# Closing the nodes of a two-layer graph network in steps inside the second layer's loop

## The edit

`finish_nodes` is no longer called after the fast path of layer 1. `convolve` gets the same arithmetic as a generator, `finish`, with one short stretch per turn of two steps: group g starts after turn 22 + 14 g, and the last group runs alone after the loop. Loads of `x1` and stores of `out` take place per group. The bias `b_lin` is now added by a one-row matmul instead of by GpSimd. Filters have two PSUM buffers instead of four, which makes room for `ps_n`. VectorE copies the first ids before anything else in layer 1, and `aggT` is cleared in four parts between the first products. The sets and the step that hold nothing but padding are skipped: 806 sets and 403 steps are left. Layer 0 also tests whether the nodes rise at least as fast along the edges as the new order needs; if they did not, the general path would be taken.

```diff
+PAD_SETS = (EDGES_P - N_EDGES) // (UNIT * P)
+REAL_SETS = SETS - PAD_SETS
+REAL_STEPS = -(-N_EDGES // (P * TS))
+LINE1_RISE, LINE1_LAG = 31.0, 132.0
+FINISH_AT, FINISH_TURNS = 22, 14
...
-            for n in range(SETS):
+            for n in range(REAL_SETS):
...
-        ps_f = [psum(f"ps_f{j}") for j in range(4)]
+        ps_f = [psum(f"ps_f{j}") for j in range(2)]
+        ps_n = ctx.enter_context(nc.psum_tensor("co_ps_n", [P, 2 * UNIT, P], FP32))
...
+        GROUPS = (NODE_STEPS - 2)
+        AFTER = FINISH_AT + GROUPS * FINISH_TURNS
+        TURNS = (REAL_STEPS + 1) // 2
...
+        def turns(engine, turn, finish):
+
+            with engine.Fori(1, FINISH_AT) as it:
+                turn(it, False, False)
+            with engine.Fori(0, GROUPS) as g:
+                step = finish(g, g * (2 * FINISH_TURNS) + 2 * FINISH_AT)
+                for i in range(FINISH_TURNS):
+                    turn(g * FINISH_TURNS + (FINISH_AT + i), False, False)
+                    next(step, None)
+                for _ in step:
+                    pass
+            step = finish(GROUPS, GROUPS * (2 * FINISH_TURNS) + 2 * FINISH_AT)
+            for it in range(AFTER, TURNS):
+                turn(it, False, it == TURNS - 1)
+                next(step, None)
+            for _ in step:
+                pass
...
# SyncE
+            def finish(g, steps):
+                sp.wait_ge(dve_finished, g * 5 + 1)
+                sp.dma_start(xs[:], node_rows(x1, g, D)).then_inc(x1_in, 16)
+                yield
...
# VectorE
+            take(0, 0)
+            take(1, 1)
             nc.vector.memset(w1_half[0][:], 0.0)
...
-            nc.vector.memset(aggT[:], 0.0).then_inc(added, 1)
...
+            def clear(part):
+
+                cols = slice(part * (NODES_P // 4), (part + 1) * (NODES_P // 4))
+                last = nc.vector.memset(aggT[:, cols], 0.0)
...
+                    if first and j < 3:
+                        clear(j + 1)
...
+            def finish(g, steps):
+                yield
+                yield
+                yield
+                dve.wait_ge(pe_finished, g * 2 + 2)
+                dve.wait_ge(x1_in, g * 16 + 16)
+                dve.wait_ge(act_finished, g * 3 + 1)
+                for b in BANKS:
+                    last = nc.vector.tensor_tensor(y[:, b], ps_n[:, b], xs[:, b], ALU.add)
+                last.then_inc(dve_finished, 1)
+                yield
+                dve.wait_ge(dve_finished, g * 5 + 2)
+                for b in range(NB):
+                    last = nc.vector.bn_stats(stats[:, b], y[:, b])
+                last.then_inc(dve_finished, 1)
+                yield
+                dve.wait_ge(dve_finished, g * 5 + 3)
+                dve.sem_inc(c["gates_passed"], 1)
+                for b in range(NB):
+                    last = nc.vector.bn_aggr(mv[:, b], stats[:, b])
+                last.then_inc(dve_finished, 1)
+                yield
+                yield
+                dve.wait_ge(act_finished, g * 3 + 2)
+                nc.vector.reciprocal(rstd[:], std[:]).then_inc(dve_finished, 1)
...
# TensorE
-                reached(pe, msg_ready, n - 3)
+                reached(pe, msg_ready, n - 1)
...
+            def finish(g, steps):
+                pe.wait_ge(out_weights_in, 64)
+                pe.wait_ge(added, steps + 1)
+                pe.wait_ge(dve_finished, g * 5 + 1)
+                for b in BANKS:
+                    last = nc.tensor.matmul(ps_n[:, b, :].rearrange("p b c -> p (b c)"), wo[:],
+                                            aggT[:, bass.ds(g * (NB * P) + b.start * P, (b.stop - b.start) * P)],
+                                            start=True, stop=True)
+                last.then_inc(pe_finished, 1)
+                yield
+                yield
+                pe.wait_ge(act_finished, g * 3 + 1)
+                for b in range(NB):
+                    nc.tensor.matmul(ps_n[:, b, :], ones_row[:], bl_row[:], start=True, stop=False)
+                    last = nc.tensor.matmul(ps_n[:, b, :], hidT[:, b], wl[:], start=False, stop=True)
+                last.then_inc(pe_finished, 1)
+                yield
...
# ScalarE
+            def finish(g, steps):
+                yield
+                act.wait_ge(pe_finished, g * 2 + 1)
+                for b in BANKS:
+                    last = nc.scalar.activation(hidT[:, b], ps_n[:, b], ACT.Tanh, bias=bo[:, 0:1])
+                last.then_inc(act_finished, 1)
+                yield
...
+                act.wait_ge(dve_finished, g * 5 + 4)
+                nc.scalar.activation(std[:], mv[:, :, 1], ACT.Sqrt, bias=c["eps"][:, 0:1]).then_inc(act_finished, 1)
...
+                act.wait_ge(dve_finished, g * 5 + 6)
+                for b in range(NB):
+                    last = nc.scalar.activation(out_rows[:, b], y[:, b], ACT.Identity, bias=shift[:, b:b + 1], scale=rstd[:, b:b + 1])
+                last.then_inc(act_finished, 1)
+                yield
+                act.wait_ge(act_finished, g * 3 + 3)
+                act.dma_start(node_rows(out, g, D), out_rows[:]).then_inc(stored, 16)
...
-        finish_nodes(nc, c, aggT, x1, w_out, b_out, w_lin, b_lin, out)
+            finish_nodes(nc, c, aggT, x1, w_out, b_out, w_lin, b_lin, out)
```

More of the change, by code:

```diff
@@ L246, in attend @@
         spread, widest, widest_row = one("spread", [P, CHUNKS + 1, 2]), one("widest", [P, 2]), one("widest_row", [1, 2])
-        line = one("line", [P, 2])
-        ends, ends1_i = one("ends", [P, 2, 4]), one("ends1_i", [P, 4], I32)
+        line, line1 = one("line", [P, 2]), one("line1", [P, 4])
+        ends, ends1_i = one("ends", [P, 3, 4]), one("ends1_i", [P, 4], I32)
         den, rden, std, rstd, shift = (one(n, [P, NB]) for n in ("den", "rden", "std", "rstd", "shift"))
@@ L397, in _ @@
             pool.iota(line[:], [[1, 2]], base=0, channel_multiplier=2, allow_small_or_imprecise_dtypes=True)
+            pool.iota(line1[:], [[1, 4]], base=0, channel_multiplier=4, allow_small_or_imprecise_dtypes=True)
             pool.iota(lane_i[:], [[0, 1]], base=0, channel_multiplier=1).then_inc(pool_set, 1)
@@ L574, in number @@
                 nc.vector.tensor_copy(ends1_i[0:STEPS // 4, :], ends[0:STEPS // 4, 0, :]).then_inc(based, 1)
+                nc.vector.tensor_tensor(ends[0:STEPS // 4, 2, :], line1[0:STEPS // 4, :], ends[0:STEPS // 4, 0, :], ALU.subtract)
                 then(nc.vector.tensor_tensor(ends[0:STEPS // 4, 1, :], ends[0:STEPS // 4, 1, :], ends[0:STEPS // 4, 0, :],
@@ L578, in number @@
                 dve.wait_ge(numbered, done)
-                then(nc.vector.tensor_reduce(widest[0:STEPS // 4, 1:2], ends[0:STEPS // 4, 1, :], mybir.AxisListType.X, ALU.max))
+                then(nc.vector.tensor_reduce(widest[0:STEPS // 4, 1:2],
+                                             ends[0:STEPS // 4, 1:3, :].rearrange("p k j -> p (k j)"), mybir.AxisListType.X, ALU.max))
                 yield
@@ L650, in _ @@
             nc.vector.tensor_scalar(line[:], line[:], LINE_RISE, -LINE_LAG, ALU.mult, ALU.add)
+            nc.vector.tensor_scalar(line1[:], line1[:], LINE1_RISE, WIN - 1 - LINE1_LAG, ALU.mult, ALU.add)
             nc.vector.tensor_scalar(sign, bits, -2.0, 1.0, ALU.mult, ALU.add).then_inc(signs_ready, 1)
@@ L668, in _ @@
                 turn = sort(k + 1) if k + 1 < CHUNKS else late
-                for n in range(k * CHUNK_SETS, (k + 1) * CHUNK_SETS):
+                for n in range(k * CHUNK_SETS, min((k + 1) * CHUNK_SETS, REAL_SETS)):
                     if n >= 1:
@@ L682, in _ @@
                     next(step, None)
[L683 to L686, removed]
+            bend(REAL_SETS - 1)
+            shares(REAL_SETS - 1)
+            add(REAL_SETS - 2)
+            add(REAL_SETS - 1)
             for _ in step:
@@ L762, in update @@
             def update(u):
-                pe.wait_ge(added, final_from(u) if u < NODE_STEPS - 1 else SETS)
+                pe.wait_ge(added, final_from(u) if u < NODE_STEPS - 1 else REAL_SETS)
                 pe.wait_ge(numbered, NUMBERED)
@@ L807, in _ @@
                     next(step, None)
-            sums(SETS - 1)
+            sums(REAL_SETS - 1)
             for _ in step:
@@ L926, in _ @@
                 next(step, None)
-            grow(SETS - 1)
+            grow(REAL_SETS - 1)
             for _ in step:
@@ L1251, in _, with convolve @@
                 act.wait_ge(stored[q], 32 * HALF)
-def convolve(nc, c, e, attr, w1, b1, w2, b2, h1, aggT):
+def convolve(nc, c, e, attr, w1, b1, w2, b2, h1, aggT, x1, w_out, b_out, w_lin, b_lin, out):
     with ExitStack() as ctx:
@@ L1273, in convolve @@
         ps_hid, ps_agg = [psum(f"ps_hid{q}") for q in range(2)], [psum(f"ps_agg{q}") for q in range(2)]
-        ps_f = [psum(f"ps_f{j}") for j in range(4)]
+        ps_f = [psum(f"ps_f{j}") for j in range(2)]
+        ps_n = ctx.enter_context(nc.psum_tensor("co_ps_n", [P, 2 * UNIT, P], FP32))
+        wo, wl, bo = one("wo", [P, D]), one("wl", [P, D]), one("bo", [P, 1])
```

(126 more changed lines are left out.)

## The computation

```python
# layer 0
h = x @ kernel
logits = leaky_relu(concat([h[src], h[dst]]) @ kernel_attention, 0.2)
scores = exp(clip(logits, -2, 2))
alpha = scores / segment_sum(scores, src)[src]
x = layernorm(x + segment_sum(h[dst] * alpha, src))
# layer 1
C = 0.5 * (cos(edge_weight * pi / 10) + 1)
Wf = (tanh(edge_attr @ W_f1 + b_f1) @ W_f2 + b_f2) * C
agg = segment_sum((x @ W_in)[src] * Wf, dst)
out = layernorm(x + tanh(agg @ W_out + b_out) @ W_lin + b_lin)
```

## Where the time went without the edit

| | |
|---|---|
| median time of 3 runs | 8541.55 us (8540.7 to 8544.62) |
| the profiled execution | 8540.12 us, its span 8538.4 us |
| TensorE matmul busy | 6438.4 us (75%) |
| VectorE busy | 3680.6 us (43%) |
| ScalarE busy | 2514.4 us (29%) |
| GpSimd busy | 6174.1 us (72%), 6464 gathers among it |
| granted TensorE clock, mean | 0.688 of full speed |
| read from HBM / written | 594.22 MB / 25.90 MB |

### One profiled run, no edit

The page is one execution under the profiler, slowest core; times in us unless marked ns, Lnnn a source line. Parts: engine busy times, 40 slices in busy tenths (PEclk is TensorE's granted clock), DMA queues, the critical chain, the costliest instruction groups (busy, mean ns, idle before and its releaser), DMA issues. The chain is left out here.

```text
span 8538.4 us, 118059 instructions
## 1 busy us (share of the span) xinstructions
PE 6438.4 (75%) x32272; PEld 5436.1 (64%) x32272; DVE 3680.6 (43%) x10459; ACT 2514.4 (29%) x6486; POOL 6174.1 (72%) x6503
## 2 busy tenths in 40 slices
PE   3577777777777777888878777777877778778786
PEld 2577776777677776777756656555656556556564
DVE  8655545555455554333333333333333333333334
ACT  1344444444444443444421111111111111111112
POOL 1577777777777777777757777777777777777774
PEclk7555555555555555555568888888888888888887
DMA  3233333333333333333322222222222222222223
GB/s 93 48 63 63 63 63 63 63 63 63 62 63 63 63 62 64 82 82 82 82 68 78 80 78 78 80 78 78 79 79 78 79 78 78 80 78 78 79 78 94
DMA packets 463591, 624.36 MB, mean 73 GB/s; under 512 B 229122, under 2 KB 305544, under 8 KB 462742
## 3 DMA queue, kind: packets, MB, share of 16 engines
q0 software_dynamic: 206848, 429.00, 21.9%
q1 hardware_dynamic: 218074, 172.14, 8.4%
q10 hardware_dynamic: 38332, 19.47, 0.8%
HBM read 594.22 MB, written 25.90 MB: 73 GB/s over the span
## 5 line engine op out<-in xcount | busy, mean ns | idle before, releaser
L412 POOL DMA_INDIRECT at_rows_all<-hv,dst_i x3232 | 3059.8, 947 | 1226.0 <-issue 971.2
L1313 POOL DMA_INDIRECT co_h_src<-h,co_src_i x3232 | 3059.6, 947 | 1047.4 <-issue 956.8
L745 PE MATMUL at_ps_agg<-at_shares_uw,at_rows_all 128*128 128x80 f32 x6464 | 1564.9, 422 | 976.4 <-DVE at_shares_uw L537 975.0
L745 PEld LDWEIGHTS at_ps_agg<-at_shares_uw,at_rows_all 128*128 128x128 f32 x6464 | 1414.7, 323 | 1115.7 <-DVE at_shares_uw L537 1099.9
L1369 DVE TENSOR_TENSOR co_msg<-co_ps_f,co_h_src 128x512 f32<-128x512 f32 x808 | 558.8, 692 | 2651.4 <-issue 1410.0
L1418 PE MATMUL co_ps_agg<-co_share,co_msg 128*128 128x64 f32 x6464 | 975.6, 300 | 835.6 <-DVE co_msg L1369 834.8
L1441 ACT ACTIVATE co_hid<-co_ps_hid,co_b_sb 128x512 f32<-128x512 f32 x808 | 555.0, 687 | 3487.8 <-PE co_ps_hid L1395 3487.8
L848 ACT ACTIVATE at_ps_z<-at_shares_uw,at_rows_all 128x80 f32<-128x80 f32 x3232 | 873.8, 316 | 2270.2 <-DMA at_rows_all<-hv,dst_i 1746.1
L747 PE MATMUL at_ps_agg<-at_shares_uw,at_ones 128*128 128x80 f32 x6464 | 1501.5, 412 | 0.0
L1418 PEld LDWEIGHTS co_ps_agg<-co_share,co_msg 128*128 128x128 f32 x6464 | 885.4, 212 | 943.5 <-DVE co_msg L1369 492.9
L1403 PEld LDWEIGHTS co_ps_f<-co_w_sb,co_hid 128*128 128x128 f32 x6464 | 1197.1, 231 | 430.3 <-issue 368.0
(11 more groups left out here) (160 smaller groups left out, 3049.4 us busy)
## 6 DMA issues: line engine op xcount, KB each, us to landing
co_at<-in_attr SPq DMA_DIRECT2D x404, 256.0 KB
at_rows_all<-hv,dst_i POOLq DMA_INDIRECT x3232
co_h_src<-h,co_src_i POOLq DMA_INDIRECT x3232
at_shares_uw<-u_d SPq DMA_DIRECT2D x808, 40.0 KB, 2.9
hv<-at_rows_all ACTq DMA_DIRECT2D x14, 458.5 KB, 5.6
at_rows_all<-in_xT SPq DMA_DIRECT2D x14, 448.0 KB, 4.5
at_keys<-in_x SPq DMA_DIRECT2D x14, 448.0 KB
x<-at_sign_row ACTq DMA_DIRECT2D x14, 448.0 KB, 3.1
```

What stands on the lines that cost most here:

```text
L412: pool.indirect_dma_start(rows[j][:, t, :], None, hv[:, :], bass.IndirectOffsetOnAxis(e["dst_i"][:, n * UNIT + t:n * UNIT + t + 1], 0)).th ...
L745: nc.tensor.matmul(sums_of[q][:, 0], rows[j][:, t, 0:D], share[q][:, t, :], start=t == 0, stop=t == UNIT - 1)
L1313: pool.indirect_dma_start(h_src[q][:, t, :], None, h1[:, :], bass.IndirectOffsetOnAxis(src_i[q][:, t:t + 1], 0)).then_inc(gathered[2 * q + ...
```

## Expected

GpSimd's gathers were taken to pace both layers. Savings of 20 us (padding), 16 us (early ids) and 80 us (tail), against 20 us of loop cost, gave 8541.55 - 116 + 20 = 8445 us, range 8418 to 8480.

## On the chip

Run time went down by 1.2%.

The changed kernel takes 8434.61 us (median of 4 runs, 8432.16 to 8439.87) against 8541.4 us before: the ratio is 0.9875, with a 95% interval of 0.9862 to 0.9887. That is 107 us less, where 96 us less were forecast; the time lies in the forecast range.

What follows compares the result with a forecast made beforehand.

Steps and rivals of the forecast that it cites:

- Gathers pace both layers: Both layers: GpSimd issues one gather after another, 1.25 us each, so work moved into layer 1's loop is nearly free.
- Sixteen padding gathers, 20 us: Both layers: eight padding gathers leave the path in each, 16 x 1.25 = 20 us.
- Early ids, 16 us: Seam between the layers: with ids copied before the sums are cleared, the first gather comes near 4359, 16 us earlier.
- The tail shrinks by 80 us to 38: Behind the last gather: thirteen of fourteen node groups move into the loop; 118 us become an estimated 38, giving 80.
- The smaller filter buffer costs nothing: Filter buffers: fewer should cost nothing, because TensorE has waited for that product already.
- 20 us of waits in the loop, from the transfers or late ids; TensorE's work fits the idle time: Layer 1's loop: just-in-time id copies and 0.9 MB per group crossing gathers cost 20 us; TensorE's work fits idle time.
- the way to the other side: Loop: thirteen groups each hold up gathers 10 us, by transfers or in-order waiting; 130 us, about 8556 us; slower 0.03.
- The allowance of 1.5 us a group: Layer 1's loop: cost allowed for each node group closed there, 20 us in all.

## Looking back

### Why the prediction was right, and where it missed

The main cause is that GpSimd's gathers set the length of layer 1, so that work of other engines moved under them is nearly free: 118.8 us lay behind the last gather before, 34.8 us after. With the closing alone put back behind the loop the kernel took 8501.89 us instead of 8434.61, so the move is worth 67 us net: 82 us less behind the last gather, against 11 us of new waits and 3 us by which layer 1 began later in the trace of the changed kernel. The rest of the 107 us is padding and seam: with neither the move nor the early ids the kernel took 8515.38 us, 25 us below before, and the early ids, with the clearing in parts, brought 13.5 us more.

- **Gathers pace both layers.** Right. Before and after, about 1.25 us lie between the starts of two gathers, and layer 1 has no gap beyond that but at its start and at the closings.
- **Sixteen padding gathers, 20 us.** Right in kind, low in size: with the padding alone left out the time fell by 25 us. Layer 1's part measured 10.8 us; why the sum is 5 us more stayed open, and single traces differ by 2 us in layer 0 alone.
- **Early ids, 16 us.** Mis-sized: the gap without gathers shrank by 13.2 us, and 13.5 us came off the time in the run that had the closing behind the loop. The forecast let the first gather follow VectorE's start by 1.9 us and took that start as unchanged. The gather follows it by 2.6 us, 2.2 of them after the ids, and VectorE starts 47.2 us after layer 0's last gather instead of 44.5; in the three other kernels traced with the padding left out it was 45.3 to 45.5, and why was not looked into. 1.3 us more went at the third step, whose ids wait for a part of the clearing.
- **The tail shrinks by 80 us to 38.** Close: by 84.0 us to 34.8, but by errors that cancel, which is luck. The bias and output matmuls were put at 3.8 us and took 10.2, and those for hidden took 3.4 instead of 1.9, both at the lower clock. The last product and its sums took 6.1 us instead of the 10 allowed, and tanh, statistics, scalings and store 15.0 us where the estimate left about 22.
- **The smaller filter buffer costs nothing.** Right: with the padding alone out and two filter buffers the gathers of layer 1 take 10.8 us less, and eight gathers are 10.0.
- **20 us of waits in the loop, from the transfers or late ids; TensorE's work fits the idle time.** This is the step that failed in its mechanism. The waits come to 11.1 us at eight of thirteen groups. All but 1.8 us of them do come through late id copies, as was said, but the transfers do not make them late. TensorE's work does, the work that was said to fit: the block of bias and output matmuls occupies it in order for up to 10.2 us, and filters, product and id copy come late. With the bias matmuls left out and every transfer kept, the block took 1.8 to 3.3 us, the waits at the groups were gone, and the kernel took 8413.92 us. An engine waiting in order had been named only as the way to the other side, at 10 us a group; it cost 0.1 to 3.7 us, and nothing at five groups. The allowance of 1.5 us a group had no row behind it, so that it was of the right order was luck.

The 10 us by which the time lies below the forecast are mainly these: 9 us less waiting than allowed, 4 us more from the tail, 3 us less from the seam.

### What to carry to other kernels

When one engine paces a loop, count first what lies behind its last instruction; work of others that depends only on finished sums can move under the loop: here the 118.8 us behind it became 34.8, for 11 us of new waits. Work moved into an engine that runs in order has to be judged by its longest unbroken block and not by its sum alone: TensorE was busy for 1612 of 2000 us in the loop, and a block of 10.2 us still reached the pacing engine through buffers of two steps, while one of 8.9 us did not. A bias that looks like a trifle on the matrix engine should be priced by its instructions, not by its arithmetic.

### What the hardware showed that was not expected

A one-row matmul is not cheaper than a full one. In the timeline of the changed kernel, in its last group, the weight loads and matmuls of a bias and an output, each in two instructions:

```profile
8410.28 0.50 PEld L1536 LDWEIGHTS co_ps_n<-co_wl,co_hidT 128*128 128x128 f32 x2 [0.22 <-issue]
8410.28 0.80 PE L1536 MATMUL co_ps_n<-co_wl,co_hidT 128*128 128x128 f32 x2
8411.00 0.50 PEld L1535 LDWEIGHTS co_ps_n<-co_bl_row,co_ones_row 1*128 1x128 f32 x2 [0.22 <-issue]
8411.00 0.79 PE L1535 MATMUL co_ps_n<-co_bl_row,co_ones_row 1*128 1x128 f32 x2
```

At a granted clock of 0.50 both take 0.50 us to load and 0.8 us to multiply, though one uses a single row of the array. The Trainium skill, "TensorE: Matmul & The Clock Gate", section "LDWEIGHTS (loading the stationary operand)", says that a load's time goes by columns and not by rows used; the trace agrees, with 0.50 us for either.

More than that, alternating the two is dearer than twice the outputs: 28 instructions took 10.2 us, and the 14 of the outputs alone 3.36 us at the same clock of 0.50 in the kernel without the bias. In the mixed block the weight load of each bias and of each output is preceded by 0.22 us of issue. Why it waits there was not tried.
